# Output stage moved one sub-tile later, and drains removed between independent VectorE operations, in a recurrent + feed-forward kernel

### Which function is being tuned?

```python
xn = layernorm(x)
# recurrent branch; per head (4 heads, DK=128, DV=256), chunks of 32
w = -exp(tanh(x_w @ w_w1.T) @ w_w2.T + w_b2)
wc = cumsum(w) within a chunk
kw, qe, ke = k*exp(wc[-1]-wc), q*exp(wc-w), k*exp(-wc)
S  = S * exp(wc[-1]) + kw.T @ v              # state, chunk after chunk
o  = qe @ S_before + tril(qe @ ke.T, -1) @ v + (q*u*k).sum(-1) * v
on = (o - mean(o)) * rsqrt(var(o) + 1e-5)    # per head
out = (on * gn_w + gn_b) * silu(g)
s  = out @ o_w.T
# feed-forward branch, hidden 3072
ff = (silu(xn @ wg.T) * (xn @ wu.T)) @ wd.T
return x + s * silu(ff)
```

### What does the change do?

Five things are changed. (1) rD1 and rD2 of sub-tile ts-1 now run after rB2 of sub-tile ts+1, and those of the last sub-tile at the end of the megatile. (2) `sb_o` (f32) becomes `sb_o2`, two bf16 buffers, and the diagonal term goes through `sb_xnt` instead of `sb_z`. (3) The `w_o` projection writes the PSUM tile `Pab` instead of `Po`, with new waits on its reader. (4) Operations that don't depend on the one before them are called through `e._e`, without a drain: per sub-tile 23 of `sb_qg`, 3 each of the diagonal product, the state scaling and the normalization, and one each of `sb_kw`, `sb_ks` and the second sum, which is 35; per megatile 3 products and 15 scalings of the q·k·u terms. (5) The normalization's products with weight, bias and gate go in place in `sb_z`.

```diff
-    sb_o = A("sb_o", [128, NH * DV], F32)
+    sb_o2 = A("sb_o2", [128, 2, NH * DV], BF16)
+    dv_ap = sb_xnt[:, 0, :]
...
             for pts in range(NST):
                 for h in range(NH):
-                    e.tensor_scalar(out=ppsc[pts][:, h, :],
+                    op = e.tensor_scalar if first[0] else e._e.tensor_scalar
+                    first[0] = False
+                    op(out=ppsc[pts][:, h, :],
...
             rC2(it, ts_)
             if ts_ + 1 < NST:
                 rB1(it, ts_ + 1)
-            rD1(it, ts_)
-            if ts_ + 1 < NST:
                 rB2(it, ts_ + 1)
-            rD2(it, s, m, ts_)
+            if ts_ >= 1:
+                rD1(it, ts_ - 1)
+                rD2(it, s, m, ts_ - 1)
+        rD1(it, NST - 1)
+        rD2(it, s, m, NST - 1)
...
# pw2_t (first matmul of rA) and pG2_t (rB1)
+            en.w(cv, st["sg_psum_rd"])
...
# pqg_v
+            first = [True]
             for h in range(NH):
                 for j, (cp, c) in enumerate(PAIRS):
-                    e.tensor_scalar(out=sb_qg[:, h, j, :],
+                    op = e.tensor_scalar if first[0] else e._e.tensor_scalar
+                    first[0] = False
+                    op(out=sb_qg[:, h, j, :],
...
# po_t (rC2)
-            en.w(cv, st.get("sg_psum_rd", 0))
...
# pov_v (rC2)
-            en.w(cv, st.get("oz_rd", 0))
-            en.w(ct, st.get("z_rd_t", 0))
+            en.w(ct, st["xnt_rd"])
+            en.w(cs, st["osq_par"][ts_ % 2])
             for h in range(NH):
-                e.tensor_scalar(out=sb_z[:, h * 256:(h + 1) * 256],
+                op = e.tensor_scalar if h == 0 else e._e.tensor_scalar
+                op(out=dv_ap[:, h * 256:(h + 1) * 256],
...
-            e.tensor_tensor(out=sb_o[:], in0=Po[:, :], in1=sb_z[:],
+            e.tensor_tensor(out=sb_o2[:, ts_ % 2, :], in0=Po[:, :], in1=dv_ap,
                             op=ALU.add)
             for h in range(NH):
-                e.tensor_scalar(out=sb_S[:, h, :], in0=sb_S[:, h, :],
-                                scalar1=sb_G[:, h, 6:7], scalar2=None,
-                                op0=ALU.mult)
-            e.drain()
+                op = e.tensor_scalar if h == 0 else e._e.tensor_scalar
+                op(out=sb_S[:, h, :], in0=sb_S[:, h, :],
+                   scalar1=sb_G[:, h, 6:7], scalar2=None, op0=ALU.mult)
...
# pgn_s (rD1)
-            e.activation(out=sb_z[:], in_=sb_o[:], func=AF.Square)
+            en.w(ct, st.get("z_rd_t", 0))
+            e.activation(out=sb_z[:], in_=sb_o2[:, ts_ % 2, :], func=AF.Square)
...
# pog_v (rD1)
             for h in range(NH):
-                e.tensor_scalar(out=sb_z[:, h * 256:(h + 1) * 256],
-                                in0=sb_o[:, h * 256:(h + 1) * 256],
+                op = e.tensor_scalar if h == 0 else e._e.tensor_scalar
+                op(out=sb_z[:, h * 256:(h + 1) * 256],
+                   in0=sb_o2[:, ts_ % 2, h * 256:(h + 1) * 256],
...
-            e.tensor_tensor(out=obf[:, 0:1024], in0=sb_z[:], in1=sb_gnw[:],
+            e.tensor_tensor(out=sb_z[:], in0=sb_z[:], in1=sb_gnw[:],
                             op=ALU.mult)
...
# psp_t and psg_v (rD2)
-            en.w(cv, st["Supd"])
+            en.w(cs, ev[f"gxK_{min(ts_ + 2, NST - 1)}"])
             en.w(cv, st.get("sg_psum_rd", 0))
...
-                    e.matmul(Po[:, half * 512:(half + 1) * 512], sb_ogT[:, c, :],
+                    e.matmul(Pab[:, half * 512:(half + 1) * 512],
+                             sb_ogT[:, c, :],
...
-            e.tensor_tensor(out=sb_sg[:], in0=Po[:, :], in1=sb_gff[:, ts_, :],
+            e.tensor_tensor(out=sb_sg[:], in0=Pab[:, :], in1=sb_gff[:, ts_, :],
                             op=ALU.mult)
```

More of the change, by code:

```diff
@@ L241, in build_program @@
     qk_ap = sb_qg[:, :, 0:4, :].rearrange("p h j t -> p h (j t)")
-    obf = sb_o[:].bitcast(BF16)
+    dv_ap = sb_xnt[:, 0, :]
     Pab = nc.alloc_psum_tensor("Pab", [128, 1024], F32)
@@ L324, in build_program @@
           "Supd": 0, "x5_rd": 0, "qk_free": 0, "sg_st": 0, "whi_rd": 0,
+          "sg_psum_rd": 0, "osq_par": [0, 0],
           "pa_free_s": 0, "pb_free_s": 0, "exp_rd": [0, 0],
@@ L797, in ppq_v @@
             for pts in range(NST):
[L798 to L801, removed]
-            e.drain()
+                op = e.tensor_tensor if pts == 0 else e._e.tensor_tensor
+                op(out=ppsc[pts][:],
+                   in0=sb_q[:, :, pts * 128:(pts + 1) * 128],
+                   in1=sb_k[:, :, pts * 128:(pts + 1) * 128],
+                   op=ALU.mult)
+            first = [True]
             for pts in range(NST):
                 for h in range(NH):
-                    e.tensor_scalar(out=ppsc[pts][:, h, :],
-                                    in0=ppsc[pts][:, h, :],
-                                    scalar1=sb_u[:, h:h + 1], scalar2=None,
-                                    op0=ALU.mult)
+                    op = e.tensor_scalar if first[0] else e._e.tensor_scalar
+                    first[0] = False
+                    op(out=ppsc[pts][:, h, :],
+                       in0=ppsc[pts][:, h, :],
+                       scalar1=sb_u[:, h:h + 1], scalar2=None,
+                       op0=ALU.mult)
             ev["ppq"] = sig(e, cv)
@@ L927, in pG1_v @@
                             op=ALU.mult)
[L928 to L932, removed]
+            e._e.tensor_tensor(out=sb_kw[:],
+                               in0=sb_ex[:, 0, 512:1024].rearrange(
+                                   "p (h t) -> p h t", h=NH),
+                               in1=sb_k[:, :, ts_ * 128:(ts_ + 1) * 128],
+                               op=ALU.mult)
             st["exp_rd"][0] = sig(e, cv)
@@ L980, in pG2_v @@
                             op=ALU.mult)
[L981 to L985, removed]
+            e._e.tensor_tensor(out=sb_ks[:],
+                               in0=sb_ex[:, 1, 512:1024].rearrange(
+                                   "p (h t) -> p h t", h=NH),
+                               in1=sb_k[:, :, ts_ * 128:(ts_ + 1) * 128],
+                               op=ALU.mult)
             st["exp_rd"][1] = sig(e, cv)
@@ L1052, in pqg_v @@
             en.w(ct, st.get("qg_rd", 0))
+            first = [True]
             for h in range(NH):
                 for j, (cp, c) in enumerate(PAIRS):
-                    e.tensor_scalar(out=sb_qg[:, h, j, :],
-                                    in0=sb_qe[:, h, 32 * c:32 * c + 32],
-                                    scalar1=sb_G[:, h, j:j + 1], scalar2=None,
-                                    op0=ALU.mult)
+                    op = e.tensor_scalar if first[0] else e._e.tensor_scalar
+                    first[0] = False
+                    op(out=sb_qg[:, h, j, :],
+                       in0=sb_qe[:, h, 32 * c:32 * c + 32],
+                       scalar1=sb_G[:, h, j:j + 1], scalar2=None,
+                       op0=ALU.mult)
             ev[f"qg{ts_}"] = sig(e, cv)
@@ L1151, in pov_v @@
             en.w(ct, ev[f"ow{ts_}"])
-            en.w(cv, st.get("oz_rd", 0))
-            en.w(ct, st.get("z_rd_t", 0))
+            en.w(ct, st["xnt_rd"])
+            en.w(cs, st["osq_par"][ts_ % 2])
             for h in range(NH):
-                e.tensor_scalar(out=sb_z[:, h * 256:(h + 1) * 256],
[L1156 to L1159, removed]
-            e.tensor_tensor(out=sb_o[:], in0=Po[:, :], in1=sb_z[:],
+                op = e.tensor_scalar if h == 0 else e._e.tensor_scalar
+                op(out=dv_ap[:, h * 256:(h + 1) * 256],
+                   in0=sb_v[:, ts_, h * 256:(h + 1) * 256],
+                   scalar1=Psm[:, 40 + 4 * ts_ + h:41 + 4 * ts_ + h],
+                   scalar2=None, op0=ALU.mult)
+            e.tensor_tensor(out=sb_o2[:, ts_ % 2, :], in0=Po[:, :], in1=dv_ap,
                             op=ALU.add)
             for h in range(NH):
-                e.tensor_scalar(out=sb_S[:, h, :], in0=sb_S[:, h, :],
-                                scalar1=sb_G[:, h, 6:7], scalar2=None,
-                                op0=ALU.mult)
-            e.drain()
+                op = e.tensor_scalar if h == 0 else e._e.tensor_scalar
+                op(out=sb_S[:, h, :], in0=sb_S[:, h, :],
+                   scalar1=sb_G[:, h, 6:7], scalar2=None, op0=ALU.mult)
             e.tensor_tensor(out=sb_S[:].rearrange("p h v -> p (h v)"),
@@ L1177, in rC2 @@
         if ts_ == 0:
-            dump(f"o_{it}", sb_o, cv, ev["osb0"])
             dump(f"S_{it}", sb_S, cv, ev["osb0"])
@@ L1183, in pgn_s @@
             en.w(cv, ev[f"osb{ts_}"])
-            e.activation(out=sb_z[:], in_=sb_o[:], func=AF.Square)
+            en.w(ct, st.get("z_rd_t", 0))
+            e.activation(out=sb_z[:], in_=sb_o2[:, ts_ % 2, :], func=AF.Square)
             ev[f"osq{ts_}"] = sig(e, cs)
         on("scalar", pgn_s)
+        st["osq_par"][ts_ % 2] = ev[f"osq{ts_}"]
         def pgn_v(e, en, ts_=ts_):
@@ L1190, in pgn_v @@
             e.reduce_sum(out=sb_gst[:, 0:4],
```

(24 more changed lines are left out.)

### What did one profiled run look like?

One profiled execution on the slowest core, in us unless ns is written; L12 is line 12 of the kernel. 1 busy time (PEld: TensorE's weight loads), 2 busy tenths in 40 slices (PEclk: granted clock), 3 DMA queues, 4 the chain that ended last, 5 costly groups with the idle time before them and its releaser, 6 DMA issues.

```text
span 4495.6 us, 35525 instructions; the slowest of 8 cores (4449.3 to 4495.6 us)
## 1 busy us (share of the span) xinstructions
PE 2189.5 (49%) x11424; PEld 987.6 (22%) x11424; DVE 1454.5 (32%) x2843; ACT 1330.8 (30%) x1424; POOL 300.4 (7%) x525
## 2 busy tenths in 40 slices
PE   0387224862258622675217752187332873248622
PEld 0132111321123211232102321033211321113211
DVE  0230442314432143322433224431343314423144
ACT  0342323423233222332223322233222422234231
POOL 1010000100011000110001000010000100001000
PEclk9998666985678766887658966598666986669856
DMA  9545004540135302352024420254203541034500
GB/s 156 100 81 91 8 10 80 84 85 5 33 75 89 61 5 52 66 87 54 10 52 75 80 47 10 56 85 73 40 10 66 90 75 28 10 75 75 94 5 15
DMA packets 88436, 257.72 MB, mean 57 GB/s; under 512 B 10206, under 2 KB 10527, under 8 KB 84639
## 3 DMA queue, kind: packets, MB, share of 16 engines
q0 software_dynamic: 83088, 221.82, 28.9%
q1 hardware_dynamic: 5168, 33.62, 3.4%
HBM read 443.65 MB, written 33.55 MB: 106 GB/s over the span
## 4 chain that ended last, share of the span: by engine, by line
PEldq 22%; DVE 20%; issue 16%; DMA 12%; ACT 10%; PEld 8%; ACTq 5%; another core or an unknown queue 3%; DVEq 2%; POOL 1%; POOLq 0%; SPq 0%
PEldq L285 21%; ACT L146 9%; DMA sb_fu<-w_fu 7%; ACTq L151 5%; DVE sb_qg L146 4%; DMA sb_x<-x 4%; DVE sb_z L146 2%; DVE sb_gst L146 2%; DMA sb_vgo<-w_g 2%; DVE sb_S L146 2%; DVE sb_o L146 2%; DVE sb_xin L146 2%; DVEq L144 2%; PEld Pab L459 1%
## 5 line engine op out<-in xcount | busy, mean ns | idle before, releaser
L146 ACT ACT_TABLE_LOAD x640 | 821.1, 1283 | 3129.9 <-PEq L285 2270.6
L459 PE MATMUL Pab<-sb_hall,sb_fd 128*128 128x512 bf16 x1536 | 395.1, 420 | 14.9 <-issue 14.9
L1245 PE MATMUL PtrT<-sb_id,sb_z 128*128 128x128 bf16 x256 | 32.4, 307 | 710.6 <-DVEq L151 710.6
L407 PE MATMUL PtrT<-sb_id,sb_xnt 128*128 128x128 bf16 x256 | 32.4, 306 | 503.9 <-DVEq L151 364.7
L146 DVE COPY sb_gff<-PtrT 128x512 bf16<-128x512 bf16 x64 | 27.2, 425 | 731.4 <-PEq L285 731.4
L577 PE MATMUL Pab<-sb_xnT,sb_fg 128*128 128x512 bf16 x768 | 195.0, 400 | 73.1 <-DMA sb_fu<-w_fu 31.2
L577 PE MATMUL Psm<-sb_xnT,sb_fg 128*128 128x512 bf16 x768 | 184.0, 383 | 67.5 <-DMA sb_fu<-w_fu 35.5
L459 PEld LDWEIGHTS Pab<-sb_hall,sb_fd 128*128 128x128 bf16 x1536 | 158.7, 106 | 238.5 <-issue 103.3
L146 DVE SCALAR_TENSOR_TENSOR sb_hall<-Pab,sb_scr 128x512 bf16<-128x512 f32 x96 | 66.4, 692 | 431.6 <-ACTq L151 427.3
L146 DVE TENSOR_SCALAR sb_qg<-sb_qe,sb_G 128x32 bf16<-128x32 bf16 x768 | 179.9, 234 | 76.6 <-ACTq L151 10.2
L557 POOL DMA_DIRECT2D sb_fg<-w_fg x192 | 108.6, 565 | 1432.9 <-PEq L285 1393.1
(11 more groups left out here) (170 smaller groups left out, 3225.3 us busy)
## 6 DMA issues: line engine op xcount, KB each, us to landing
sb_fg<-w_fg POOLq DMA_DIRECT2D x192, 256.0 KB, 4.0
sb_fu<-w_fu POOLq DMA_DIRECT2D x192, 256.0 KB, 4.9
sb_fd<-w_fd POOLq DMA_DIRECT2D x64, 768.0 KB, 7.8
sb_x<-x SPq DMA_DIRECT2D x32, 512.0 KB, 3.5
sb_vgo<-w_v POOLq DMA_DIRECT2D x8, 2048.0 KB, 16.9
sb_vgo<-w_g POOLq DMA_DIRECT2D x8, 2048.0 KB, 13.7
sb_vgo<-w_o POOLq DMA_DIRECT2D x8, 2048.0 KB, 16.1
out<-sb_sg POOLq DMA_DIRECT2D x32, 512.0 KB, 5.4
```

The lines of the kernel that those rows point to most:

```text
L146: return fn(*a, **k)
L407: e.transpose(Ptr[:, c * 128:(c + 1) * 128], sb_xnt[:, 0, c * 128:(c + 1) * 128], sb_id[:])
L459: e.matmul(bank[:, 0:512], sb_fd[:, par, hc, :], sb_hall[:, hc, :], start=(hc == 0), stop=(hc == NHC - 1))
L1245: e.transpose(Ptr[:, c * 128:(c + 1) * 128], sb_z[:, c * 128:(c + 1) * 128], sb_id[:])
```

### How long did it take before?

| what | value |
|---|---|
| time before, median of 2 runs | 4494.17 us (4493.38 to 4494.95) |
| the profiled execution's own time | 4497.15 us |
| span of its slowest core | 4495.6 us (all cores 4449.3 to 4495.6) |
| PE / PEld busy | 2189.5 us (49%) / 987.6 us (22%) |
| DVE busy | 1454.5 us (32%) |
| ACT busy | 1330.8 us (30%) |
| chain that ended last, by engine | PEldq 22%, DVE 20%, issue 16%, DMA 12%, ACT 10% |

### Did it help?

The edit saved 5.7% of the run time.

The kernel after is faster: the ratio to the kernel before is 0.9432, with a 95% interval of 0.9378 to 0.9485. Applied to the 4494.17 us of before that is 4239 us (4215 to 4263).

What follows compares the result with a forecast made beforehand. It took the recurrent stage's serial chain across VectorE, ScalarE and TensorE as the bound, no engine full. Savings of 38.8 us per megatile, 310 us over eight, less 10 to 20 us, gave 4200 us, range 4110 to 4300.

Steps and rivals of the forecast that it cites:

- Every wait and gap on VectorE is paid, no engine is full: Recurrent stage: a 51.0 us sub-tile is one serial chain across VectorE, ScalarE and TensorE, tied together by VectorE's program order.
- Undrained operations save 170 ns each, 27 us per megatile: VectorE, 158 operations per megatile: 76 ns gaps alone save 12 us; overlap of the fixed part brings it to 27 us.
- The Square is hidden, 9.8 us per megatile: VectorE's 3.69 us wait before its sums is filled by `sb_qg`: 2.4 us in three sub-tiles, 2.58 in the last.
- Normalizing from bf16 saves 2 us: VectorE's normalization: each operation falls from 414 to about 292 ns, 16 times, 2 us per megatile.
- The projection wait of 5.9 us stays: VectorE's wait for the projection is unchanged at 5.9 us, as rD2 still stands ahead of the next rC1.
- Some 10 to 20 us come back, through the first matmul of the next sub-tile's decay factors (rA), which now waits for the reader of `Pab`: Deduction from the 310 us gain over eight megatiles: rA's matmul waits for the reader of `Pab`, costing 10 to 20 us.
- The rival that a whole output chain of about 18 us would be strung on at the end of each megatile (4640 us): First sub-tile loses its output part but keeps its period, so 18 us is added per megatile; chance of slower 0.03.

### Why was the prediction right, and which term was mis-sized?

The main cause of the gain is that 158 drains per megatile (512 tokens; each core runs eight, with one recurrent stage in each) are gone from a serial chain on VectorE. With those drains put back into the kernel after, it gained only 0.8% (ratio 0.9921) instead of 5.7%. With them removed from the kernel before, and nothing else, the recurrent stages of one core lost 171 of 1750 us (162 by the medians of all eight cores); with the whole change, 259.5 (255 by the medians).

One stage, taken apart operation by operation on VectorE (218.67 us before, 187.15 us after):

| what | us per stage |
|---|---|
| 24 `sb_qg` products, four blocks: 7.43 to 3.39 each | -16.2 |
| q·k·u terms: 7.50 to 4.19 | -3.3 |
| diagonal product 1.41 to 0.89, state scaling 1.65 to 1.14, normalization 1.89 to 1.11, four times | -7.2 |
| `sb_kw`, `sb_ks`, second sum: 0.16 each, four times | -1.9 |
| wait ahead of the first sum: 13.65 to 0.76 | -12.9 |
| wait ahead of `sb_qg`: 1.85 to 5.40 | +3.6 |
| wait for the projection: 23.02 to 25.15 | +2.1 |
| wait ahead of `sb_whi`: 5.41 to 7.31 | +1.9 |
| waits ahead of `sb_qt` +0.75, `sb_ke` +0.7, `sb_mt` +0.7, diagonal product +0.4 | +2.6 |
| sum | -31.3 |

- **"Every wait and gap on VectorE is paid, no engine is full": held.** The stage shrank by 31.5 us, and the time outside the stages, 2745 us before and 2740 us after, moved by less than it differs between cores (2702 to 2745 us before).
- **"Undrained operations save 170 ns each, 27 us per megatile": held.** The first four lines are 28.6 us. About 1.1 of them are the bf16 source (the first of the four normalizing operations, still drained, went from 414 to 346 ns, 16 operations), so 27.5 us are left for 158 operations: 174 ns each. The argument was right too: beyond the gap of 76 ns, the fixed part of the operation overlaps. The products still show 228 ns each but start every 141 ns. The Trainium skill says in "VectorE: DVE Perf Modes", section "The DRAIN you can't avoid", that the next operation does not start until the pipe is empty and that chaining operations without semaphores does not skip this, and it adds that "A next op that is not held starts earlier". If the first sentence held here without the second, only the gap of about 76 ns would have gone, 12 us per megatile. The trace agrees with the second: operations without an explicit drain between them started before the one ahead of them had ended.
- **"The Square is hidden, 9.8 us per megatile": held.** It was 12.9 - 3.6 = 9.3 us.
- **"Normalizing from bf16 saves 2 us": right in sign, half the size,** 1.1 us. I had taken the 292 ns of the diagonal product, a one-operation TENSOR_SCALAR of the same shape; the normalization has two operations (subtract, multiply) and takes 346 ns.
- **"The projection wait of 5.9 us stays": it grew.** VectorE's four waits for the projection were 7.0, 6.4, 6.2 and 5.6 us in the stage of after, 25.1 us instead of 23.0. The forecast had put this term at nothing.
- **"Some 10 to 20 us come back, through the first matmul of the next sub-tile's decay factors (rA), which now waits for the reader of `Pab`": the step that was mis-sized, and for the wrong reason.** About 6.6 us per stage came back, some 53 us in all (the last three lines ahead of the sum). Instead of 310 - 15 = 295 us the stages gave 259.5, and instead of 4200 us the ratio gives 4239. The time fell within the forecast because the large terms were right; the reason given for the small one was not. The named wait was not it: with the projection back in `Po` and that wait gone, the stages took 1494.9 us, no less than the 1490.9 of the kernel after.

Three things took the 6.6 us, and the first two could have been read beforehand. (`sb_mt` is the masked score matrix, `sb_whi` the input of the decay matmuls, `sb_qt` and `sb_ke` are products with what ScalarE's Exp writes.) First, in the second sub-tile no output part runs any more. In the kernel before, TensorE and ScalarE prepared the score matrix and the input of `sb_whi` while VectorE multiplied with the feed-forward branch (1.23 us); without that product VectorE waits 1.08 us instead of 0.33 ahead of `sb_mt`, and 1.34 instead of 0.27 ahead of `sb_whi`. One sub-tile later the new wait for the reader of `Pab` makes it 1.09 instead of 0.27, but that one only takes the place of a wait for the `o` matmuls right behind it. Together this is 1.9 + 0.7 us. Second, the drains removed at `sb_kw` and `sb_ks` were not on the path: there the end of ScalarE's next Exp decides, and the waits ahead of `sb_qt` and `sb_ke` grew by 0.75 + 0.7 us where 1.3 had been saved. Third, TensorE's work became slower. The first projection of the stage, by window (granted clock behind POOL), is in the kernel before:

```profile
2172.10:2177.60 5.50, 5.41 (x16) 1.93 (x16) 0.00 (x0) 0.00 (x0) 0.00 (x0) 0.66 0.01 3
```

and in the kernel after, with the 11 us ahead of it:

```profile
2071.00:2082.00 11.00, 1.01 (x8) 0.77 (x8) 6.97 (x17) 1.49 (x2) 0.00 (x0) 0.50 0.00 0
2082.90:2089.50 6.60, 6.45 (x19) 2.18 (x20) 0.00 (x0) 0.00 (x0) 0.00 (x0) 0.56 0.01 2
```

A granted clock of 0.50 is the lower of the two levels, 1.2 GHz; the projection begins there and ends at the upper one, 2.4 GHz, and in the kernel after the rise comes later: read in steps of 1 us, the clock is 1.00 from 2176 us on in the kernel before, with 1.6 us of the projection left, and from 2089 us on in the kernel after, with 0.4 us left. Over a stage the wait for the projection grew by 2.1 us. It is not the tile, since the projection took 6.50 us when it was put back into `Po`, and 6.42 us in `Pab`. The Trainium skill says in "TensorE: Matmul & The Clock Gate", section "What's actually happening", that "the default state is throttled, and activity releases the throttle". The trace agrees: 0.50 while TensorE is nearly idle (1.01 us busy of 11), higher within the projection. Why the rise came later here than before was not isolated.

**The rival that a whole output chain of about 18 us would be strung on at the end of each megatile (4640 us) fell.** The chain is strung on: the last two run one after the other, 2144.70 to 2180.83 us. But the first two sub-tiles are 26.8 us long each (`sb_qg` starts at 2014.13, 2040.90 and 2067.66) instead of 43.9 and 51.0 (2117.91, 2161.84 and 2212.84), so it is only moved.

**The two halves do more together than apart.** The new order alone (with the bf16 buffers) gave 35 us of stage time, the drains alone 171, both 259.5: 53 us more than the sum, 6.7 per stage. By the medians of all eight cores it is 34, 162 and 255 us, 59 us more than the sum. Most of it lies in VectorE's two waits on TensorE in the stage, for the projection and for the `o` matmuls. As means over the eight stages they are 26.1 us before, 29.2 with the new order alone, 30.8 with the drains alone, and 27.9 with both. Each half alone loses 3 to 5 us there, both together lose 1.8. So about 6 of the 6.7 us are this loss, paid less than once instead of twice. In the stage looked at, the granted clock was 0.61 before and 0.58 to 0.59 in all three others; with the drains removed between the 24 products alone it was 0.57, and the two waits were 29.1 us. That the loss goes through the clock is what these rows suggest; no run held the clock fixed, so it stays open.

### What carries over to other kernels?

Where a wrapper drains before every operation, look for runs of small independent ones on a serial chain: here each such drain cost 174 ns, less than half of it visible as a gap, and removing 158 of them per megatile was worth about five times as much as a reordering of the whole stage. A gain summed up from shortened operations should be cut by what the next wait takes back, which is read by asking, for each shortened operation, whether another engine already ended the next wait. Here the matmuls behind an idle stretch of TensorE also ran in part at the lower granted clock, and the part changed with the schedule; two changes measured apart did not add up (35 and 171 us, together 259.5).

### What did the runs show of the hardware?

- Independent VectorE operations without a drain overlap: 128x32 products of 228 ns each started every 141 ns; drained ones started every 310 ns. The 128x128 scalings went from 0.33 to about 0.16 us apart (starts at 2096.10 and 2096.44 before; four in 0.73 us, the next four 0.64 us behind them, after), and two 128x512 products from 0.50 to 0.34 us apart.
- The 16 matmuls of the stage's first projection took 5.41 us in the kernel before, in a window with a mean granted clock of 0.66, and 6.42 us in the kernel after, in one with 0.56, with the same shapes.
- ScalarE had 640 table loads of 1283 ns each among its 1424 instructions, before and after. In the stage looked at there are 29 of them; 25 stand in the chain that ended last before (32 us of 218.67) and 21 after. The four that left it are those ahead of the Square, which the new order hides; the others stayed.
